# A transformer layer in one kernel: the order and the starting addresses of its on-chip buffers are changed

**Trace summary.** One profiled execution on the slowest core, in us unless ns is written; L12 is line 12 of the kernel. 1 busy time (PEld: TensorE's weight loads), 2 busy tenths in 40 slices (PEclk: granted clock), 3 DMA queues, 4 the chain that ended last, 5 costly groups with the idle time before them and its releaser, 6 DMA issues.

```text
span 502.7 us, 7649 instructions
## 1 busy us (share of the span) xinstructions
PE 491.7 (98%) x2224; PEld 381.6 (76%) x2224; DVE 416.9 (83%) x1218; ACT 413.1 (82%) x733; POOL 145.1 (29%) x162
## 2 busy tenths in 40 slices
PE   7899999999999999999999999999999999999995
PEld 5566676776676678888888888888888888888885
DVE  6888989989977579769779798797897977977866
ACT  5977778678656798989989889899898898998974
POOL 6445265265273002001231231212312212121022
PEclk9999999999999999999999999999999999999998
DMA  6840000000000001121230211202302112022012
GB/s 171 280 118 16 1 0 2 2 1 1 2 0 1 1 2 35 34 63 38 67 106 21 83 64 61 84 22 82 104 21 83 61 56 92 21 83 63 22 42 65
DMA packets 37530, 26.02 MB, mean 52 GB/s; under 512 B 1873, under 2 KB 32642, under 8 KB 37506
## 3 DMA queue, kind: packets, MB, share of 16 engines
q1 hardware_dynamic: 37234, 25.60, 16.2%
q10 hardware_dynamic: 272, 0.13, 0.1%
HBM read 14.43 MB, written 11.27 MB: 51 GB/s over the span
## 4 chain that ended last, share of the span: by engine, by line
PE 87%; DMA 4%; DVE 4%; ACT 3%; POOL 1%; issue 1%; SPq 1%; POOLq 0%; DVEq 0%; ACTq 0%
PE ps_h L1623 45%; PE ps_yt L1410 11%; PE ps_y L1623 5%; PE ps_u L1623 5%; PE ps_g L1623 4%; PE ps_max L1367 3%; PE ps_s L1392 3%; PE ps_s L1394 3%; DMA w_raw<-w_mlp_t_dram 2%; PE ps_prep L1342 2%; PE ps_prep L1423 2%; PE ps_t L1623 1%; PE ps_prep L1337 1%; DMA x_sb<-x_dram 1%; PE ps_max L1423 1%
## 5 line engine op out<-in xcount | busy, mean ns | idle before, releaser
L1623 PE MATMUL ps_h<-h_hi,w_hi 128*128 128x512 f32 (+1 forms) x520 | 199.2, 385 | 0.0
L1623 PE MATMUL ps_h<-h_lo,w_hi 128*128 128x512 f32 (+1 forms) x520 | 198.7, 384 | 0.0
L1623 PEld LDWEIGHTS ps_h<-h_hi,w_hi 128*128 128x128 f32 x520 | 97.7, 188 | 20.3 <-ACT h_full L725 0.2
L1623 PEld LDWEIGHTS ps_h<-h_lo,w_hi 128*128 128x128 f32 x520 | 97.7, 188 | 20.1
L473 POOL TENSOR_TENSOR ln_rstd<-ln_var,minus_half 128x8 f32<-128x8 f32 (+2 forms) x20 | 28.4, 1419 | 174.1 <-DVE ln_var L294 172.5
L1076 DVE SCALAR_TENSOR_TENSOR h_full<-ps_u,scales,gate 128x512 f32<-128x512 f32 x64 | 46.4, 746 | 35.9 <-ACT gate L714 35.9
L1410 PE MATMUL ps_yt<-probs,xa 128*128 128x512 f32 (+1 forms) x192 | 74.7, 492 | 0.1
L725 ACT ACTIVATE h_full<-ps_h,scales 128x512 f32<-128x512 f32 x64 | 44.1, 688 | 23.3 <-PE ps_h L1623 11.2
L584 ACT ACTIVATE probs<-ps_s 128x512 f32<-128x512 f32 (+1 forms) x96 | 45.2, 493 | 21.7 <-PE ps_s L1394 21.1
L1087 DVE TENSOR_TENSOR h_lo<-h_full,h_hi 128x512 fp32r<-128x512 f32 x64 | 46.1, 737 | 16.8 <-ACT h_hi L730 16.7
L523 POOL TENSOR_TENSOR x_sb<-x_sb,y_ln 128x512 f32 (+1 forms) x13 | 33.7, 2593 | 79.8 <-DVE y_ln L1106 79.8
(11 more groups left out here) (164 smaller groups left out, 936.0 us busy)
## 6 DMA issues: line engine op xcount, KB each, us to landing
x_sb<-x_dram SPq DMA_DIRECT2D x7, 512.0 KB, 3.9
y_rows<-y_blocks SPq DMA_DIRECT2D x14, 256.0 KB, 2.0
y_tok<-y_rows SPq DMA_DIRECT2D x14, 256.0 KB, 2.8
out_dram<-x_sb SPq DMA_DIRECT2D x14, 256.0 KB, 2.3
x_rows<-x_blocks SPq DMA_DIRECT2D x13, 256.0 KB, 2.0
xt_raw<-x_rows SPq DMA_DIRECT2D x13, 256.0 KB, 3.1
w_raw<-w_mlp_t_dram SPq DMA_DIRECT2D x1, 2816.0 KB, 12.4
out_dram<-x_sb SPq DMA_DIRECT2D x4, 128.0 KB, 2.1
```

Of the source, the lines that this page charges most:

```text
L1623: ins = pe.matmul(bank, w[:, chunk, cols], h[:, k, :], start=(k == 0 and n == 0), stop=(k == len(weights) - 1 and n == len(passes) - 1))
```

**Old kernel.**

| | before |
|---|---|
| median of 3 runs | 504.04 us (504.01 to 504.34) |
| the profiled execution, its own time / span | 504.44 / 502.7 us |
| TensorE busy (matmul) | 491.7 us, 98% |
| VectorE busy | 416.9 us, 83% |
| ScalarE busy | 413.1 us, 82% |
| GpSimd busy | 145.1 us, 29% |
| mean granted TensorE clock | 0.996 |
| moved by DMA | 26.02 MB |

**Computes.**

```python
def attn(h):                                  # h = layernorm(x)
    latent = h @ W_basis.T                    # 1024 x 64
    v = h @ W_v.T + b_v
    scores = einsum('bqr,bkr->bqk', latent, latent) / sqrt(R)
    att = softmax(where(causal, scores, -inf))
    return (att @ v) @ W_o.T + b_o
def ffn(h):                                   # weights are -1, 0 or 1, with a scale per output
    h = silu(tlin(h, w1)) * tlin(h, w2)       # 128 -> 512
    h = gelu(tlin(h, h1)); h = gelu(tlin(h, h2))   # 512 -> 512, twice
    return tlin(h, w3)                        # 512 -> 128
x = x + layernorm(attn(layernorm(x)))
x = x + layernorm(ffn(layernorm(x)))
```

**Modification.** The order of the buffers changes, and with it where each begins; no instruction is added or removed. The two buffers of statistics, `bn` and `post_bn` (192 bytes per partition each), stand ahead of `x_sb`. The wide buffers follow (all of a size that is a multiple of 512 bytes), then `w_x` and `o_sb` (rows of 129 elements), then the narrow ones. An unused buffer of 64 bytes, `to_line`, stands last before the scopes. In scope `one`, the one-column `w_mean` moves from the middle to the end.

With 32 bytes for each of the four constants ahead, `x_sb`, `w_hi` and `w_lo` began at 128 bytes past a multiple of 512 before and begin at a multiple of 512 after. `xn2`, `xt_hi`, `xt_lo`, `xn`, `probs` and `yt_sb` began at 160 past a multiple of 256, the hidden activations at 192 past one; after the change the former begin at multiples of 512, the latter at multiples of 256.

```diff
+        bn = sb("bn", [P, NT, 6])
+        post_bn = sb("post_bn", [P, NT, 6])
         x_sb = sb("x_sb", [P, B * NT, C])
         w_hi = sb("w_hi", [P, WK, HID], F32R)
         w_lo = sb("w_lo", [P, WK, HID], F32R)
-        scales = sb("scales", [P, 4, KC])
-        s_down_col = sb("s_down_col", [P, 1])
         ident = sb("ident", [P, P])
         mask_own = sb("mask_own", [P, BANK], BF16)
         row_max_t = sb("row_max_t", [Q, P])
+        xn2 = sb("xn2", [P, GT, C])
+        xt_hi = sb("xt_hi", [P, 1, BANK], F32R)
+        xt_lo = sb("xt_lo", [P, 1, BANK], F32R)
+        xn = [sb(f"xa{i}", [P, NT, C]) for i in range(3)]
+        probs = sb("probs", [P, probs_cols])
+        yt_sb = sb("yt_sb", [P, T])
+        w_x = sb("w_x", [P, C + 1])
+        o_sb = [sb(f"o_sb{p}", [P, NT, C + 1]) for p in range(2)]
+        scales = sb("scales", [P, 4, KC])
+        s_down_col = sb("s_down_col", [P, 1])
         ones = sb("ones", [P, 2])
         lo_max = sb("lo_max", [P, 1])
         lo_parts = sb("lo_parts", [P, B - 1])
         no_lo = sb("no_lo", [1, 1], I32)
-        bn = sb("bn", [P, NT, 6])
         ln_mean = sb("ln_mean", [P, NT])
...
-        post_bn = sb("post_bn", [P, NT, 6])
         post_v = sb("post_v", [P, NT])
...
         minus_half = sb("minus_half", [P, NT])
-        o_sb = [sb(f"o_sb{p}", [P, NT, C + 1]) for p in range(2)]
-        xn2 = sb("xn2", [P, GT, C])
-        xt_hi = sb("xt_hi", [P, 1, BANK], F32R)
-        xt_lo = sb("xt_lo", [P, 1, BANK], F32R)
-        xn = [sb(f"xa{i}", [P, NT, C]) for i in range(3)]
-        probs = sb("probs", [P, probs_cols])
-        yt_sb = sb("yt_sb", [P, T])
-        w_x = sb("w_x", [P, C + 1])
+        sb("to_line", [P, 16])
...
             b_o_pad = sb("b_o_pad", [P, P], F32, one)
-            w_mean = sb("w_mean", [P, 1], F32, one)
             neg = sb("neg", [P, P], F32R, one)
...
             row_max = sb("row_max", [P, 2, Q], F32, one)
+            w_mean = sb("w_mean", [P, 1], F32, one)
```

More of the change, by code:

```diff
@@ L110, in layer_kernel @@
         w_x = sb("w_x", [P, C + 1])
+        o_sb = [sb(f"o_sb{p}", [P, NT, C + 1]) for p in range(2)]
+        scales = sb("scales", [P, 4, KC])
+        s_down_col = sb("s_down_col", [P, 1])
+        ones = sb("ones", [P, 2])
+        lo_max = sb("lo_max", [P, 1])
+        lo_parts = sb("lo_parts", [P, B - 1])
+        no_lo = sb("no_lo", [1, 1], I32)
+        ln_mean = sb("ln_mean", [P, NT])
+        ln_var = sb("ln_var", [P, NT])
+        ln_rstd = sb("ln_rstd", [P, NT])
+        ln_t = sb("ln_t", [P, NT])
+        ln_both = sb("ln_both", [P, NT, 2])
+        ln_bias = sb("ln_bias", [P, NT])
+        post_v = sb("post_v", [P, NT])
+        post_r2 = sb("post_r2", [P, NT])
+        post_rstd = sb("post_rstd", [P, NT])
+        post_t = sb("post_t", [P, NT])
+        minus_half = sb("minus_half", [P, NT])
+        sb("to_line", [P, 16])
         s_down_row = xn[2][:, 0, :]
```

**Predicted.** TensorE was taken to bound the kernel, busy 98% of the span, with its pace unchanged. The only term was 0.4 us off the program's ends: 504.0 - 0.4 = 503.6 us, range 500.8 to 505.2.

**Effect.** Change in run time: -0.69%.

The kernel after takes 500.42 us (500.29 to 501.31) against 504.03 us (504.01 to 504.34) before, a ratio of 0.9931 with a 95% interval of 0.9913 to 0.9948. It is faster by 3.6 us. The profiled execution of after took 501.31 us, span 499.5 us, and was the longest of its four; against the trace of the kernel before it holds 3.2 us of span, and the rest of the median's gain is seen in no trace.

The account below looks back on a forecast made before the run.

Parts of the forecast that it names:

- What bounds the kernel: Feed-forward inner step: TensorE busy all of its 20 us, 98% of the span, so gains on VectorE and ScalarE stay hidden.
- so I expect their pace to stay: Feed-forward products on xt_hi and h_hi: both 392 to 396 ns despite different starts, so 15 steps of 20.21 us unchanged.
- The rival in the same direction: Wide products: start of the moving operand sets the pace, 5 ns off each of some 1,400, 7 us; no chance of its own.
- The ends of the program: First load of x, move of the row of maxima, last stores: of 8.4 us, 0.4 us likeliest won, 0.8 if a tenth.
- Engines colliding: Feed-forward steps: buffers beginning alike slow VectorE's passes; 0.1 us wait at ps_h in 15 steps, 505.5 us; slower 0.18.

**Why the prediction was wrong.**

It put the time at 503.6 us (500.8 to 505.2), most likely within 0.2%; it came to 500.42 us, 0.7% faster and just below the range.

**The main cause.** Each fp32r product of 512 columns takes 227 ns from one start to the next when the streamed activations and the weights begin at the same remainder modulo 256 bytes, 229 ns when the activations are 64 bytes further on, and 232 to 234 ns at the other distances, all multiples of 32 (the distance is the start of the activations' buffer less that of the weights, modulo 256 bytes). Before, the hidden activations stood at distance 64 and the transposed inputs (xt_hi, xt_lo) at 32; after, both stand at 0. A step of the feed-forward part makes 88 such products for 512 tokens: 64 hidden ones, 8 of the down-projection, 16 on the transposed inputs. TensorE has no idle time there, so 64 products with 1.7 ns less and 24 with about 4 ns less give 0.2 us a step and 3.0 us in the loop, of the 3.2 us by which the two traces differ and the 3.6 us between the medians. The distances and what six layouts measured:

| layout | distance, hidden and transposed inputs | 64 hidden products, us | step, us | time, us |
|---|---|---|---|---|
| before | 64, 32 | 14.65 | 20.21 | 504.03 |
| the whole change | 0, 0 | 14.51 to 14.60 | 20.0 | 500.42 |
| weights moved alone (to a multiple of 512) | 192, 160 | 14.92 | 20.52 | 508.27 |
| activations moved alone (to multiples of 256) | 128, 128 | 14.87 | 20.45 | 507.37 |
| whole change, all shifted by 32 bytes | 0, 0 | 14.52 | 19.98 | 500.85 |
| before, hidden activations shifted by 192 | 0, 32 | 14.54 | 20.13 | 503.05 |

The kernel before took 504.11 us beside the two half changes and 504.51 us beside the last two rows. These last two were forecast from the distance before they ran: 500 to 501 us, which held, and 501.5 to 502.5 us, where the gain came in the hidden products and the time came out 0.5 us above the range. Part of that is the kernel before (504.51 us, against which 1.5 us were won). The other part is that products at distance 0 which follow a run of slower ones take up their own pace late: in that layout the first 8 hidden products of a step take 1.85 us and the 8 of the down-projection 1.85 us, 231 ns each, and the other 56 hidden ones 226.6 ns.

**What bounds the kernel: right.** TensorE was taken as the bound with no idle time in the feed-forward part, and in each layout the change of the loop's length, which is a change of its pace (from 3.1 us shorter to 4.7 us longer), is within 0.7 us of the change in time.

**The step that failed** was "so I expect their pace to stay". It rested on 392 and 396 ns for products on two kinds of operand that begin at different places within 64 bytes, read as the same. They were not. In that trace the 16 products of a step on xt_hi and xt_lo took 3.72 us, 232.5 ns each, and the 64 on hidden activations 14.65 us, 228.9 ns each: the 4 ns in the mean duration were the effect itself, 1%, which over some 1,400 products is worth 5 us and more. Where an engine is busy all the time, a difference of 1% in its most frequent instruction has to be priced and not rounded off. The prediction also compared only each buffer's own start, and not its start with that of the weights (w_hi).

**The rival in the same direction: half right.** The prediction named as a rival that the start of the streamed (moving) operand sets the pace, at a price of 5 ns a product, for 7 us. The engine and the size of the effect were right (up to 7 ns); the start alone was the wrong variable. With only the activations moved to multiples of 256 the kernel took 507.37 us, slower than before. And the gain was 3.6 us and not 7 because the hidden products, 64 of 88, had already stood at the second best distance and won 1.7 ns each (14.65 to 14.54 us for 64).

**The ends of the program: faster loads, no gain shown.** The whole forecast gain of 0.4 us was to come from the first load of x, the last stores and one move of a row of maxima (8.4 us together), because the rows of x now begin at a multiple of 512 bytes. The loads did get shorter: those of 512 KB took 3.5 to 3.6 us (median of a trace) in the four traces with x at such a start and 3.7 to 3.9 us in the four without. The last stores of 128 KB went from 2.1 to 2.2 us. What the loads bring in time is not shown. The feed-forward loop began at 184.84 to 185.74 us in the former four traces and at 185.38 to 186.05 us in the latter; three of the former four have the whole change's layout, and they alone spread over 0.9 us.

**Engines colliding: it did not happen.** The prediction's way to a slower kernel was that VectorE's passes grow because the buffers they read begin at the same place, and that tight handovers of ps_h pass this on to TensorE. It misread the row behind this: there ScalarE waited 11.2 us for TensorE's ps_h and the 10.1 us for VectorE's h_lo, while TensorE had no idle time in the step. VectorE's passes take 745 and 684 ns after, 746 and 684 before. With rows of products run once with the other engines idle and once with ScalarE and VectorE working throughout, the pace was the same within 0.3 ns at each of six pairs of starts. This way's own price, 505.5 us, and that of the rival with 7 us, 497 us, both lay outside the range that the prediction stated.

**Two reads that are not independent.** The Trainium skill, "TensorE: Matmul & The Clock Gate", section "Step-by-step: what each phase is for", has TensorE read the streamed and the stationary operand through two independent ports, so that loading the next weights takes nothing from the running matmul. By that rule the distance between them would not matter; here it moves the pace by up to 7.5 ns (226.6 to 234.1), so for fp32r products the measurement decides against the independence of the two reads. That the load takes read bandwidth from the product is not shown by it: the difference between distances 0 and 32 shrinks from 6.8 to 0.6 ns as the weights shrink from 128 to 32 columns, but the pace at distance 0 rises from 226.6 to 231.9 ns. The same page, section "Wait — 56ns, not 53.3ns?", gives 215.7 ns from one warm matmul of 512 columns to the next; no row of 32 fp32r products here averaged less than 226.6 ns, at a granted clock of 1.00 (2.4 GHz).

**What to carry to other kernels.**

When TensorE is busy all the time with fp32r products that each load their own weights, let the streamed buffer and the weights begin at the same remainder modulo 256 bytes; a pad in the wrong place costs as much (508.27 us) as the right one wins. Test a layout as a whole: here each half of a good change was a loss by itself (508.27 and 507.37 us). And before a layout is called neutral, take the step from one matmul to the next, per operand, out of the trace to 1 ns, and multiply by the count.

**What the runs showed of the hardware.**

- The pace of back-to-back fp32r products of 128x512 with full-width weights, each with its own load, depends on the distance of the two operands modulo 256 bytes: 226.6 ns at 0, 229.4 at 64, 233 to 234 at 32, 96, 128, 160, 192 and 224. Shifting both by 32 gave 227.5 ns.
- Shifting either operand by a whole 256 bytes changed 226.6 ns to 227.8 and 228.4 ns.
- With 64 and 32 columns of weights the dependence fades, and the pace goes towards the slow one (230.0 and 231.9 ns at distance 0). Why a fuller load is faster at a matching distance is open.
- Plain float32 products of 512 columns showed 859 and 858 ns at distances 0 and 32. The attention's 16 with w_basis_x (32 matmuls in the trace) took 16.1 us at distance 32 before and at 0 after. Its others (ps_yt, 49.5 us) stand at distance 0 in both kernels and say nothing on this.
- The attention's fp32r products of lat_hh with itself stand at distance 0 in both kernels, while their own start moved from 224 to 0 past a multiple of 256: 482 ns and 23.0 us in both.
- Behind a run of products at distance 32 (234 ns each), the first eight at distance 0 took 1.85 us (231 ns each) and the next 56 took 226.6 ns each. Why is open.
- The loads of x of 512 KB took 3.5 to 3.6 us in four traces with x_sb at a multiple of 512 bytes, and 3.7 to 3.9 us in four with it 32 or 128 past one.
